# A state-space mixer's tile loop written out: constants in place of the loop's registers on four engines

### Which function is being tuned?

```python
def ssm_forward(input_states, ...):          # 64 heads of 64, state 128
    proj = input_states @ in_proj_w.T
    gate, hBC, dt = split(proj)
    hBC = silu(conv1d(hBC, taps=4) + conv_b)
    hs, Bmat, Cmat = split(hBC)
    dt = softplus(dt + dt_bias)
    L = exp(segsum(A * dt))
    Y_diag = (C B^T * L) @ (hs * dt)         # inside a chunk
    states = B^T @ (decay * hs * dt)         # from chunk to chunk
    Y_off = C @ states * exp(cumsum(A * dt))
    y = Y_diag + Y_off + D * hs
    yg = y * silu(gate)
    return (norm_w * yg * rsqrt(mean(yg * yg) + eps)) @ out_proj_w.T
```

### What does the change do?

The loop over turns is no longer a loop of the engines: Python writes each turn out. `it` is then a plain number, so `Tile` takes its branch for numbers (`first`), and tile numbers, addresses, scalars' places and the values that semaphores are waited for become constants. The work, its order and its waits are the same. In `mixer_stream` the branch serves TensorE, ScalarE, VectorE and SyncE in all groups, and GpSimd in group 0.

```diff
             else:
-                with en.e.Fori(first, FT // U) as it:
+                for it in range(first, FT // U):
                     for u in range(U):
                         run(b, it, u)
```

### Where does the old version spend its time?

How to read it: one execution, slowest core, us unless ns; L and a number is a source line. 1 busy time by engine, 2 the same in 40 slices (tenths; PEclk the granted TensorE clock), 3 DMA queues, 4 the chain that set the end, 5 groups by cost and what they waited for, 6 DMA issues and landing times.

```text
span 2464.1 us, 45422 instructions
## 1 busy us (share of the span) xinstructions
PE 1991.0 (81%) x12166; PEld 1613.9 (65%) x12166; DVE 1690.0 (69%) x3745; ACT 1468.5 (60%) x3985; POOL 955.3 (39%) x1016
## 2 busy tenths in 40 slices
PE   4785858778459545999989999989989996498885
PEld 4664746666437344788877887878877885377762
DVE  5665747566424476888889888998889886353334
ACT  1463727456224245888887788878887885145551
POOL 0120302012243210444444665547654665535551
PEclk8797969879679867999999999999999998699998
DMA  4160472112433401444444554445544553834456
GB/s 124 41 192 11 159 112 97 41 51 79 186 99 108 146 17 49 144 153 145 143 133 136 168 158 130 166 136 174 161 140 136 162 165 104 262 93 143 142 144 263
DMA packets 164399, 321.21 MB, mean 130 GB/s; under 512 B 31552, under 2 KB 101312, under 8 KB 161408
## 3 DMA queue, kind: packets, MB, share of 16 engines
q1 hardware_dynamic: 149728, 279.52, 37.1%
q0 software_dynamic: 14496, 39.73, 4.4%
HBM read 239.10 MB, written 84.30 MB: 131 GB/s over the span
## 4 chain that ended last, share of the span: by engine, by line
PE 54%; DVE 16%; ACT 10%; issue 7%; DMA 6%; SPq 2%; POOL 2%; PEldq 1%; DVEq 1%; ACTq 1%; PEld 1%; POOLq 0%
PE bank L2029 13%; PE bank L2085 7%; PE bank L2057 5%; ACT work L697 5%; PE bank L2070 3%; PE bank L2078 3%; PE bank L2043 3%; PE bank L1044 2%; PE bank L2454 2%; DMA chosen_rows<-experts_yo,experts_xt 2%; DVE nmax L617 2%; DMA experts_xt<-sorted_rows 2%; DVE cv L2196 2%; PE bank L1073 2%; PE bank L2052 1%
## 5 line engine op out<-in xcount | busy, mean ns | idle before, releaser
L2029 PE MATMUL bank<-h_hi,wi 128*128 128x512 f32 x1024 | 400.5, 432 | 1.0 <-ACTq L153 1.0
L2196 DVE SCALAR_TENSOR_TENSOR cv<-bank,cw,cv 128x511 f32<-128x511 f32 (+2 forms) x384 | 287.3, 748 | 68.7 <-ACT cv L2126 43.3
L2120 ACT ACTIVATE l_mat<-l_mat,cum_tok 128x128 f32<-128x128 f32 x1024 | 315.7, 429 | 0.0
L2249 POOL TENSOR_TENSOR xdec<-xdt,dec_tok 128x384 f32<-128x384 f32 x128 | 107.4, 839 | 383.7 <-DVE xdt L2186 351.2
L2264 POOL TENSOR_TENSOR yg<-yd,sgt 128x512 f32<-128x512 f32 x128 | 227.7, 1779 | 73.0 <-DVE yd L2203 73.0
L2085 PE MATMUL bank<-wo,yg 128*128 128x256 f32 x1024 | 242.4, 380 | 1.4 <-POOL yg L2264 1.4
L2029 PEld LDWEIGHTS bank<-h_hi,wi 128*128 128x128 f32 x1024 | 193.3, 189 | 61.1 <-issue 23.3
L2029 PE MATMUL bank<-h_lo,wi 128*128 128x512 f32 x512 | 202.2, 395 | 0.0
L2085 PEld LDWEIGHTS bank<-wo,yg 128*128 128x128 f32 x1024 | 184.8, 190 | 21.8 <-POOL yg L2264 1.8
L2257 POOL TENSOR_TENSOR gates<-gates,sq 128x512 f32<-128x512 f32 x128 | 163.3, 1276 | 73.9 <-ACT sq L2137 73.5
L836 POOL CAST w_hi<-w_raw 128x512 fp32r<-128x512 f32 x32 | 19.5, 610 | 439.6 <-ACTq L153 297.4
(11 more groups left out here) (383 smaller groups left out, 5007.1 us busy)
## 6 DMA issues: line engine op xcount, KB each, us to landing
wi<-in_weights_split SPq DMA_DIRECT2D x128, 512.0 KB, 3.8
l_mat<-running_sums SPq DMA_DIRECT2D x128, 512.0 KB, 4.8
experts_xt<-sorted_rows SPq DMA_DIRECT2D x174, 129.0 KB, 2.2
experts_got<-chosen_rows SPq DMA_DIRECT2D x32, 512.0 KB, 9.3
wo<-out_weights_normed SPq DMA_DIRECT2D x128, 128.0 KB, 2.0
w_raw<-in_wi SPq DMA_DIRECT2D x32, 256.0 KB, 2.6
in_weights_split<-w_hi SPq DMA_DIRECT2D x32, 256.0 KB, 2.9
in_weights_split<-w_lo SPq DMA_DIRECT2D x32, 256.0 KB, 3.0
```

Of the source, the lines that this page charges most:

```text
L2029: mm = e.matmul(dst[:, :], l, r[:, k, tok], start=(n == 0), stop=(n == 3 * KD - 1))
L2120: last = e.activation(part, part, ACT.Relu, bias=cum_tok[:, c, hh, bass.ds(w.g, 1)], scale=-1.0)
L2196: e.scalar_tensor_tensor(out=cv[:, w.two, n:SEQ], in0=PSX[w.two][:, 0:SEQ - n], scalar=cw[:, bass.ds(w.f, 1), TAPS - 1 - n], in1=cv[:, w.t ...
```

### What were the times without the change?

| | |
|---|---|
| median of 3 executions | 2475.47 us (2467.14 to 2482.45) |
| profiled execution, its own time | 2465.92 us |
| its span in the trace | 2464.1 us |
| TensorE busy | 1991.0 us, 81% of the span |
| VectorE busy | 1690.0 us, 69% |
| ScalarE busy | 1468.5 us, 60% |
| GpSimd busy | 955.3 us, 39% |
| share of the chain that ended last | TensorE 54%, VectorE 16%, ScalarE 10%, issue 7%, DMA 6% |

### Did it help?

Faster: a run takes 0.8% less time than it did.

The kernel with the turns written out takes 2454.6 us (median of 8 executions, 2446.25 to 2461.59) against 2474.26 us (8 executions, 2467.14 to 2482.45) before: a ratio of 0.992 with a 95% interval of 0.9901 to 0.9939, some 20 us less.

A forecast was written before the change was run, and what follows sets the result against it. The prediction took TensorE as all but full in the looped steps, VectorE just behind; 76 steps x 0.24 us gave 18 us at most, reduced to 15 us, so 2460 us, range 2445 to 2476 us.

The forecast's parts named there:

- the loop's branch costs nothing: Looped mixer steps: no longer step where a turn ends, so the change can win only what registers cost inside a step.
- the step would fall from 8.06 to 7.82 us: Looped steps on TensorE: 0.24 us less in each of 76 steps, 18 us at most.
- took 3 us off: Sum over looped steps: 15 us instead of 18, as VectorE has only 0.12 us of slack and steps may not close fully.
- ScalarE's fourteen small activations would issue faster with constants: ScalarE ahead of its first tap: an earlier tap brings VectorE to 7.70 us, so TensorE sets the step at 7.82 us.
- VectorE's wait of 0.36 us for ScalarE's tap: VectorE's only wait on another engine in its step; removing it was to give 8.06 - 0.36 = 7.70 us.
- straight code might stall on being fetched: ScalarE or VectorE standing still 0.5 us more in 76 steps: about 2513 us; slower by over 1%, chance 0.06.

### Why the size was right and the engine was wrong

**That the loop's branch costs nothing, and only registers inside a step do: right.** With the loop kept on all engines and only the scalars of VectorE's taps at a constant place, the step is 7.82 us, as in straight code. In the kernel before no step on TensorE is longer at the end of a turn (six steps, each 8.04 to 8.07 us). The compare-and-branch that closes a turn is recorded with a median of 45 ns on ScalarE, SyncE and GpSimd, 56 ns on VectorE and 208 ns on TensorE's queue, and it ran beside other work: VectorE's, from 1093.32 to 1093.38 us, under a product that lasted until 1093.44. The Trainium skill, "Advanced Engine Details and Errata", section Control Flow Timing, puts a compare-and-branch at about 108 ns; the durations recorded here lie on both sides of that, and they are what counts for this kernel.

**That the step would fall from 8.06 to 7.82 us, because a written-out step without routing showed 7.82: right.** It is 7.82 us after. 76 steps x 0.24 us are 18.2 us; the mixer's stream became 18.0 us shorter (1069.7 to 1051.7 us), and the median fell from 2474.26 to 2454.6 us, a ratio of 0.992 (0.9901 to 0.9939). The 7.82 us are TensorE's step without a pause, and so they come out whichever engine causes the pause: the right size says nothing for the mechanism. The prediction took 3 us off because VectorE, at 7.70 us, would have only 0.12 us of slack, and came to 2460 us. That was not needed: VectorE's own step shrank as well, to 7.82 - 0.36 = 7.46 us, as it now waits 0.36 us a step for TensorE's turning, and TensorE is without a gap in 50 us.

**That ScalarE's fourteen small activations would issue faster with constants: wrong, and this is the step of the prediction that failed.** ScalarE takes 3.53 us from the first of them to its tap before and 3.54 us after. With the turns written out on every engine but VectorE the time did not move (ratio 0.9994, 0.9973 to 1.0015; step 8.06 us). These activations have an address operation each, but only the first of each of their two groups carries a wait. The rest run ahead: in one step of the kernel before, the eight address operations of the decay matrix ran from 1093.40 to 1094.26 us, while ScalarE was at work on earlier activations, and the first activation that needs them started at 1094.28.

**The main cause is three address operations of VectorE in each step, those of the convolution's taps.** Each works out a scalar's address from the loop's register, and each carries the wait for what the tap needs, so it starts only when that has ended: between two taps it ran from 1098.37 to 1098.42 us, after the first had ended at 1098.33 and before the second started at 1098.47. A ring of dependences runs through them: ScalarE's first tap, VectorE's three taps, ScalarE's tanh, ScalarE's other work, the next first tap. From tanh to tanh it took 8.05 us, the step itself. With only VectorE's turns written out the kernel took 2458.7 us (ratio 0.9939, 0.9922 to 0.9956); with the loop kept and only those three addresses constant it took 2458.67 us (0.9949, 0.9932 to 0.9965). Both have steps of 7.82 us and a mixer stream of 1052 us, the whole gain of the stream with all engines written out (1051.7). By the whole time they won 14.6 us against 19.7; the three intervals overlap, and no trace shows a further part in the mixer. From the first tap's start to the next product it is 2.45 us with the address operations (1097.58 to 1100.03) and 2.23 to 2.24 without; the hand-over from ScalarE's tap to the first of VectorE's fell from 0.16 to 0.03 us. Together that is some 0.34 us, which by this estimate takes the ring to about 7.71 us, below TensorE's 7.82. TensorE then sets the step, so only 0.24 of the 0.34 us became time.

**Where the misreading came from.** The prediction took VectorE's wait of 0.36 us for ScalarE's tap as a sign that ScalarE was late for a reason of its own. A wait inside a ring only says that the two depend on each other. The tanh that opens ScalarE's part of the ring waited 1.26 us for VectorE's last tap in the same step; followed one dependence further back, the chain would have led to VectorE. The control shows the difference: with the state updates' addresses made constant, four operations a step off the ring, VectorE's wait for ScalarE's tap grew from 0.36 to 0.60 us, and the step was 8.08 us, no shorter than the 8.06 before. That is the trace of a single execution.

**That straight code might stall on being fetched: it did not.** The two instruction queues of the profile, before and after:

```profile
q8 instruction: 64, 1.05, 0.2%
q14 instruction: 111, 0.91, 0.1%
```

```profile
q8 instruction: 91, 1.49, 0.2%
q14 instruction: 128, 1.05, 0.2%
```

They moved 1.05 and 0.91 MB before and 1.49 and 1.05 MB after. That is 0.58 MB more, beside steps of an even 7.82 us. The Trainium skill, "Runtime: NRT & Kernel Launch", section Instruction fetch mechanics, says that "a long kernel doesn't need to 'fit in IRAM'", since the sequencer streams it; this trace agrees.

### What carries over to other kernels?

In this loop registers were not dear by number but by place: look for an address operation that carries a wait and stands between two dependent instructions on the ring that sets the step. Such a loop need not be written out for the sake of its branch; a constant address for those few operands shortened the step as much here. In that run, though, the taps read the weights of other tiles. A kernel that computes the same would first have to bring each tile's weights to the constant place, and what that costs no run here shows. Where two engines wait for each other in every step, follow the ring once around before saying which of them is late, and measure a small gain by start times and counts, since busy shares hide stalls of 0.2 us.

### What was not expected of the hardware?

An address operation is recorded with a median of 57 ns on VectorE's queue, yet it lengthens the distance of two dependent taps by about 0.11 us ((2.45 - 2.23) / 2) and the hand-over from ScalarE by 0.13 us. The fourteen address operations of ScalarE in a step, recorded with medians of 35 to 46 ns, cost nothing that can be seen.
